# Multiplying and splitting one step ahead of layer 1, with the first factors in PSUM

**Trace summary.** One profiled execution on the slowest core, in us unless ns is written; L12 is line 12 of the kernel. 1 busy time (PEld: TensorE's weight loads), 2 busy tenths in 40 slices (PEclk: granted clock), 3 DMA queues, 4 the chain that ended last, 5 costly groups with the idle time before them and its releaser, 6 DMA issues.

```text
span 525.9 us, 6791 instructions
## 1 busy us (share of the span) xinstructions
PE 448.7 (85%) x2540; PEld 337.7 (64%) x2540; DVE 255.4 (49%) x263; ACT 178.8 (34%) x277; POOL 364.3 (69%) x316
## 2 busy tenths in 40 slices
PE   7956788887888888998878888898878888898897
PEld 7944465665666666666656666576646665576696
DVE  2054445556555555355456654255555555335400
ACT  1022322333334333234433334323433344323332
POOL 6777877788777777778777777788877778710000
PEclk9977777699979999899999999999999998999999
DMA  3188677776666646665655655565565645553000
GB/s 95 39 195 203 181 174 173 176 178 171 168 183 166 177 119 165 166 167 156 161 143 149 171 130 140 164 172 136 146 165 157 166 131 139 135 147 110 1 1 0
DMA packets 52395, 75.17 MB, mean 143 GB/s; under 512 B 14694, under 2 KB 32619, under 8 KB 52363
## 3 DMA queue, kind: packets, MB, share of 16 engines
q1 hardware_dynamic: 42378, 72.17, 49.2%
q0 software_dynamic: 9984, 2.58, 5.4%
HBM read 70.36 MB, written 4.34 MB: 142 GB/s over the span
## 4 chain that ended last, share of the span: by engine, by line
PE 46%; issue 11%; POOL 11%; DVE 10%; ACT 9%; DMA 6%; SPq 6%; ACTq 0%
POOL emb L290 10%; PE l_ps L358 8%; PE x_ps L312 8%; DVE low L545 6%; PE x_ps L308 5%; ACT high L445 5%; SPq L213 4%; PE prod_ps L344 4%; DMA rows<-extra 4%; PE x_ps L310 4%; PE x_ps L309 4%; PE mlp_ps L380 3%; PE x_ps L319 3%; DVE z L538 3%; ACT x L451 3%
## 5 line engine op out<-in xcount | busy, mean ns | idle before, releaser
L290 POOL DMA_INDIRECT emb<-in_tables,rows_at x288 | 333.8, 1159 | 87.7 <-issue 87.1
L538 DVE TENSOR_TENSOR z<-z,first 120x1024 f32<-120x1024 f32 (+1 forms) x128 | 138.5, 1090 | 87.7 <-DMA z<-rows 87.6
L545 DVE TENSOR_TENSOR low<-z,high 120x1024 fp32r<-120x1024 f32 (+1 forms) x96 | 100.4, 1046 | 142.8 <-ACT high L445 142.8
L308 PE MATMUL x_ps<-high,ws_h 120*128 120x512 f32 x160 | 79.9, 499 | 45.0 <-DVE low L545 43.3
L445 ACT CAST high<-z 120x1024 fp32r<-120x1024 f32 (+1 forms) x96 | 87.0, 906 | 25.5 <-DVE z L538 25.5
L358 PEld LDWEIGHTS l_ps<-prod,w_sb 128*128 128x128 f32 x624 | 78.2, 192 | 3.7
L358 PE MATMUL l_ps<-prod,w_sb 128*128 128x128 f32 x624 | 80.5, 275 | 0.0
L308 PEld LDWEIGHTS x_ps<-high,ws_h 120*128 120x128 f32 x160 | 33.1, 207 | 71.1 <-issue 41.7
L310 PE MATMUL x_ps<-low,ws_h 120*128 120x512 f32 x160 | 69.1, 432 | 0.0
L309 PE MATMUL x_ps<-high,ws_l 120*128 120x512 f32 x160 | 69.0, 431 | 0.0
L466 ACT COPY prod<-prod_ps 128x640 f32<-128x640 f32 x64 | 44.4, 693 | 71.8 <-PE prod_ps L344 71.8
(11 more groups left out here) (29 smaller groups left out, 223.2 us busy)
## 6 DMA issues: line engine op xcount, KB each, us to landing
z<-rows SPq DMA_DIRECT2D x96, 384.0 KB
z<-rows SPq DMA_DIRECT2D x96, 96.0 KB
first<-rows SPq DMA_DIRECT2D x32, 192.0 KB
z<-rows SPq DMA_DIRECT2D x32, 192.0 KB
emb<-in_tables,rows_at POOLq DMA_INDIRECT x288
rows<-emb SPq DMA_DIRECT2D x32, 72.0 KB
w_sb<-in_w SPq DMA_DIRECT2D x3, 640.0 KB
rows<-emb SPq DMA_DIRECT2D x32, 54.0 KB
```

The costliest lines, as they stand in the source:

```text
L290: pool.indirect_dma_start(emb[:, s % EMBS, j, :], None, tables, bass.IndirectOffsetOnAxis(ap=rows_at[:, g, at:at + 1].bitcast(U32), axis=0 ...
L308: nc.tensor.matmul(out_ps[:, :], ws_h[0:K, c, :], high[0:K, c, :], start=start, stop=False)
L538: nc.vector.tensor_tensor(z[0:K, s % ZS, at, :], z[0:K, s % ZS, at, :], first[0:K, s % ZS, :].unsqueeze(1).broadcast_to([K, n, COLS]), ALU ...
L545: nc.vector.tensor_tensor(low[0:K, at, :], z[0:K, s % ZS, at, :], high[0:K, at, :], ALU.subtract).then_inc(split_low, 1)
```

**Old kernel.**

| what | value |
|---|---|
| median of 3 runs | 524.59 us (524.07 to 527.87) |
| the profiled execution's own time | 527.86 us |
| its span | 525.9 us, mean granted clock 0.942 |
| PE busy | 448.7 us (85%) |
| POOL busy | 364.3 us (69%) |
| DVE busy | 255.4 us (49%) |
| ACT busy | 178.8 us (34%) |
| DMA packets, bytes | 52395, 75.17 MB |
| turning x, line 328, PE matmuls | x256, 36.1 us busy |
| transposing x1, line 319, PE matmuls | x128, 20.9 us busy |
| line 319's wait for ACT's copy of x1 | 21.0 us, 31 times |
| other gathers of POOL, line 281 | x24, 30.3 us busy, 9.6 us idle before them |
| from 238 to 302 us | PE busy 54.60 of 64.00 us, POOL 50.90 (x44), clock 1.00 |
| from 302 to 366 us | PE busy 56.88 of 64.00 us, POOL 50.90 (x43), clock 0.97 |
| from 430 to 494 us | PE busy 56.26 of 64.00 us, POOL 25.78 (x21), clock 0.97 |
| from 494 to 526 us | PE busy 28.95 of 32.00 us, POOL 0.00 |

**Computes.**

```python
# e: (1024, 39, 16)
def _cin(inputs, weights):                       # W0: (39*39, 128), W1: (39*128, 128)
    X0 = Xi = inputs
    res = []
    for W in weights:
        z = jnp.einsum('bmd,bnd->bdmn', X0, Xi)
        z = z.reshape(z.shape[0], z.shape[1], M0 * Xi.shape[1])
        Xi = jnp.einsum('bdp,po->bod', z, W)
        res.append(Xi)
    return jnp.sum(jnp.concatenate(res, axis=1), axis=-1)
h = jnp.concatenate([_cin(e, [W0, W1]), dense_ctx], axis=1)
h = jnp.maximum(h @ W_top1 + b_top1, 0.0)
h = jnp.maximum(h @ W_top2 + b_top2, 0.0)
y = h @ W_top3
```

**Change tried.**

- `high` has two buffers. ACT rounds step s+1, and DVE multiplies and splits it, while TensorE is in step s. DVE's `spread_x(s)` comes after the splitting of step s+1.
- Before a step's multiplications ACT copies `first` to a PSUM bank, `first_ps`, and DVE's multiplications read their first factor there. The bank is taken from the dense layers, which keep one of two while steps run.
- TensorE's order in a step is changed: the first piece of layer 1 comes before the transposes of `x1`.
- x is turned by four transposes against the identity in place of four float32 matmuls with `pick`. They write 126 columns each, of which DVE reads every third.
- Rows are read with one DMA per piece rather than two, over 126 partitions rather than 120 (the added ones have zero weights). The scratch in HBM has eight places rather than four, and the rows of the three extra fields are written once per group, four DMAs together.

```diff
-SCRATCH = 4
+SCRATCH = 2 * GROUP
-K = NM * BANDS
+FIELDS = 42
+K = FIELDS * BANDS
-SHARES = ((0, 32), (32, 40))
...
-        high = sb("high", [P, SPLIT_CHUNKS, COLS], F32R)
+        high = sb("high", [P, 2, SPLIT_CHUNKS, COLS], F32R)
-        x_ps = bank("x_ps", BLOCKS * NM)
+        x_ps = bank("x_ps", BLOCKS * K)
+        first_ps = bank("first_ps", COLS)
-        mlp_ps = [bank(f"mlp_ps{i}", 512) for i in range(2)]
+        mlp_ps = bank("mlp_ps", 512)
...
             def load(s):
...
-                for share in SHARES:
-                    load_rows(s, first[:, s % ZS, :], share, 0, 0, 1)
+                sp.dma_start(first[0:K, s % ZS, :], rows_of(s, 0, 0, 1)).then_inc(first_loaded[s % ZS], 16)
                 for piece, chunks in enumerate(PIECES):
-                    for share in SHARES:
-                        load_rows(s, z[:, s % ZS, chunks_of(piece), :].rearrange("p c e -> p (c e)"), share, CHUNKS,
-                                  chunks[0], len(chunks))
+                    sp.dma_start(z[0:K, s % ZS, chunks_of(piece), :].rearrange("p c e -> p (c e)"),
+                                 rows_of(s, CHUNKS, chunks[0], len(chunks))).then_inc(loaded[s % ZS][piece], 16)
...
             def turn_x(s):
-                pe.wait_ge(made, NP * s + 1)
+                pe.wait_ge(first_ready, s + 1)
...
-                    last = nc.tensor.matmul(x_ps[:, g * NM:(g + 1) * NM], first[0:K, s % ZS, g * P:(g + 1) * P],
-                                            pick[0:K, :], start=True, stop=True)
+                    last = nc.tensor.transpose(x_ps[:, g * K:(g + 1) * K], first[0:K, s % ZS, g * P:(g + 1) * P],
+                                               eye[0:K, 0:K])
...
             for s in range(STEPS):
+                layer1(s, 0)
                 if s:
                     turn_x1(s - 1)
                 fill(s, 0)
+                layer1(s, 1)
                 if s:
                     multiply_layers(s - 1, 0)
-                layer1(s, 0)
-                turn_x(s)
-                if s:
-                    multiply_layers(s - 1, 1)
-                layer1(s, 1)
                 fill(s, 1)
                 layer1(s, 2)
+                if s:
+                    multiply_layers(s - 1, 1)
+                turn_x(s)
                 fill(s, 2)
                 layer1(s, 3)
...
+            def copy_first(s):
+                act.wait_ge(first_loaded[s % ZS], 16 * (s // ZS + 1))
+                if s:
+                    act.wait_ge(made, NP * s)
+                nc.scalar.copy(first_ps[0:K, :], first[0:K, s % ZS, :]).then_inc(first_ready, 1)
             def round_high(s, piece):
                 act.wait_ge(made, NP * s + piece + 1)
-                if s:
-                    act.wait_ge(used, NP * (s - 1) + piece + 1)
+                if s >= 2:
+                    act.wait_ge(used, NP * (s - 2) + piece + 1)
...
             for s in range(STEPS):
                 if s:
                     copy_x1(s - 1)
                     copy_x1t(s - 1)
+                if s + 1 < STEPS:
+                    copy_first(s + 1)
+                    round_high(s + 1, 0)
+                    round_high(s + 1, 1)
                 end_fill(s, 0)
-                round_high(s, 0)
                 if s:
                     copy_prod(s - 1, 0)
-                round_high(s, 1)
+                if s + 1 < STEPS:
+                    round_high(s + 1, 2)
+                end_fill(s, 1)
                 if s:
                     copy_prod(s - 1, 1)
-                round_high(s, 2)
-                end_fill(s, 1)
...
                 nc.vector.tensor_tensor(z[0:K, s % ZS, at, :], z[0:K, s % ZS, at, :],
-                                        first[0:K, s % ZS, :].unsqueeze(1).broadcast_to([K, n, COLS]),
+                                        first_ps[0:K, :].unsqueeze(1).broadcast_to([K, n, COLS]),
                                         ALU.mult).then_inc(made, 1)
...
             def take_low(s, piece):
                 dve.wait_ge(split_high, SPLIT * s + piece + 1)
+                if s:
+                    dve.wait_ge(used, NP * (s - 1) + piece + 1)
...
-            for s in range(STEPS):
-                multiply_fields(s, 0)
-                multiply_fields(s, 1)
-                take_low(s, 0)
-                multiply_fields(s, 2)
-                take_low(s, 1)
-                multiply_fields(s, 3)
-                spread_x(s)
-                take_low(s, 2)
+            for s in range(STEPS + 1):
+                if s < STEPS:
+                    multiply_fields(s, 0)
+                    multiply_fields(s, 1)
+                    take_low(s, 0)
+                    multiply_fields(s, 2)
+                    take_low(s, 1)
+                    multiply_fields(s, 3)
+                    take_low(s, 2)
+                if s:
+                    spread_x(s - 1)
```

More of the change, by code:

```diff
@@ L72, in constants, with build @@
 def constants():
-    pick = np.zeros((P, NM), np.float32)
-    pick[BANDS * np.arange(NM), np.arange(NM)] = 1
     own = np.zeros((STRIPS, OWNERS, D, OWNERS), np.float32)
     own[:, range(OWNERS), :, range(OWNERS)] = 1
-    return np.eye(P, dtype=np.float32), pick, own.reshape(P, OWNERS)
-def build(nc, ids, tables, dense, w0a, w0b, w1, wt1, wt1d, wt2, wt3, b1, b2, eye_d, pick_d, own_d, x_d, out):
+    return np.eye(P, dtype=np.float32), own.reshape(P, OWNERS)
+def build(nc, ids, tables, dense, w0a, w0b, w1, wt1, wt1d, wt2, wt3, b1, b2, eye_d, own_d, x_d, out):
     with ExitStack() as ctx:
@@ L94, in build @@
         eye = sb("eye", [P, P])
-        pick = sb("pick", [P, NM])
         zero = sb("zero", [STEP, D])
@@ L123, in build, with top_bank @@
         x1_ps = [bank(f"x1_ps{i}", COLS) for i in range(2)]
-        x_ps = bank("x_ps", BLOCKS * NM)
+        x_ps = bank("x_ps", BLOCKS * K)
+        first_ps = bank("first_ps", COLS)
         prod_ps = bank("prod_ps", STRIPS, 512)
         l2_ps = bank("l2_ps", 512)
-        mlp_ps = [bank(f"mlp_ps{i}", 512) for i in range(2)]
+        mlp_ps = bank("mlp_ps", 512)
+        def top_bank(u, i):
+            alone = TOPS[u][1] is None and i % 2
+            return (first_ps if alone else mlp_ps)[:, 0:len(TOPS[u][0]) * GB]
         def top_columns(u):
@@ L146, in build @@
         written = sem("written")
+        extra_written = sem("extra_written")
+        first_loaded = [sem(f"first_loaded{i}") for i in range(ZS)]
+        first_ready = sem("first_ready")
         loaded = [[sem(f"loaded{i}_{j}") for j in range(NP)] for i in range(ZS)]
@@ L163, in build @@
         stored = sem("stored")
-        CONSTS = 3
-        WRITES = 3
+        CONSTS = 2
+        WRITES = 2
         W1_LOADS, W1_FIELDS = 4, 10
@@ L171, in chunks_of @@
             return slice(PIECES[piece][0], PIECES[piece][-1] + 1)
-        def loads_of(piece):
-            return len(SHARES) * (2 if piece == 0 else 1)
         def layer2_in(s):
@@ L192, in _, with write_extra @@
         def _(sp):
+            def write_extra(g):
+                sp.wait_ge(extra_gathered[g % 2], 16 * EXTRA * (g // 2 + 1))
+                for i in range(GROUP):
+                    sp.dma_start(x_d[(GROUP * g + i) % SCRATCH, MAIN:NF, :].rearrange("k (b e) -> b k e", e=D),
+                                 extra[i * STEP:(i + 1) * STEP, g % 2, :, :]).then_inc(extra_written, 16)
             def write(s):
@@ L196, in write @@
                 sp.wait_ge(gathered[s % EMBS], 16 * SLOTS * (s // EMBS + 1))
-                sp.dma_start(x_d[at, 0:MAIN, :].rearrange("f (a e) -> (f a e)", e=D).rearrange("(p e) -> p e", p=P),
+                sp.dma_start(x_d[at, 0:MAIN, :].rearrange("f e -> (f e)").rearrange("(p e) -> p e", p=P),
                              main).then_inc(written, 16)
@@ L200, in write, with rows_of @@
                              main[0:AGAIN_P, :]).then_inc(written, 16)
[L201 to L217, removed]
+            def rows_of(s, band, begin, count):
+                base = x_d[s % SCRATCH, begin:begin + 1, :]
+                return bass.AP(base.tensor, base.offset, [[COLS, FIELDS], [band * COLS, BANDS], [1, count * COLS]])
             def load(s):
                 sp.wait_ge(written, 16 * WRITES * (s + 1))
+                sp.wait_ge(extra_written, 16 * GROUP * (s // GROUP + 1))
                 if s == 0:
@@ L225, in load @@
                     sp.wait_ge(x_turned, s - ZS + 1)
-                for share in SHARES:
-                    load_rows(s, first[:, s % ZS, :], share, 0, 0, 1)
+                sp.dma_start(first[0:K, s % ZS, :], rows_of(s, 0, 0, 1)).then_inc(first_loaded[s % ZS], 16)
                 for piece, chunks in enumerate(PIECES):
-                    for share in SHARES:
-                        load_rows(s, z[:, s % ZS, chunks_of(piece), :].rearrange("p c e -> p (c e)"), share, CHUNKS,
-                                  chunks[0], len(chunks))
+                    sp.dma_start(z[0:K, s % ZS, chunks_of(piece), :].rearrange("p c e -> p (c e)"),
```

(86 more changed lines are left out.)

**Predicted.** POOL's gathers were taken to bound the kernel: 461 us less 43 us of stretch gives about 418, plus 64 us behind them 482, plus 3 us for unevenness 485 us; 80% range 468 to 509.

**Effect.** The kernel now needs 4.0% less time.

| | before | after |
|---|---|---|
| median | 526.23 us (4 runs) | 505.6 us (4 runs, 503.95 to 507.27) |
| ratio, 95% interval | | 0.9598 [0.9522, 0.9674] |
| the profiled execution's own time, and its span | 527.86 us, 525.9 us | 507.27 us, 505.4 us |
| PE busy | 448.7 us | 427.3 us |
| POOL busy | 364.3 us | 335.5 us |

The kernel became 4.0% faster, 20.6 us; the forecast was 485 us, a gain of some 40. Medians in this document are of all executions of a kernel, the ratios leave out those over 1.5% slower than its fastest.

A forecast was written before the change was run, and what follows sets the result against it.

The forecast's parts named there:

- two chains of nearly the same pace: Whole kernel: POOL's gathers with their issue take 461 us, TensorE is busy 448.7 us, side by side at almost the same pace.
- a PSUM operand frees the gathers: DVE's multiplications with `first` in PSUM no longer stretch POOL's gathers: 43 us less; stretching as before was the strongest no-gain case.
- POOL's pace alone sets the end: After the change TensorE alone would end near 447 us, so POOL decides: gathers end at about 418 us, kernel at 482.
- 43.3 us of waiting for the split: TensorE's wait inside the steps for DVE's `low`; splitting one step ahead removes nearly all of the 43.3 us.
- 21.0 us for ACT's copy of `x1`: TensorE's wait inside the steps; the first piece of layer 1 ahead of the transposes hides the 21.0 us.
- Turning x by transposes: On TensorE, transposes in place of the former turning of x save about 36.1 - 20.9 = 15 us.
- the excess beside the subtractions: Gather stretch beside DVE's subtractions of two SBUF operands; only the multiplications' 58%, 43 us of about 74 us, was to go.
- the same 64 us behind it: From POOL's end to the kernel's end: some 64 us before the change, taken as unchanged after it.
- One DMA per piece was to halve SyncE's issues: SyncE's row loads: one DMA per piece halves the issues; five per cent more bytes should not matter.
- DVE read PSUM a little more slowly: DVE's multiplications: reading PSUM is a little slower, but DVE is far from full; no size given.
- TensorE alone would end near 447 us: TensorE's chain without POOL's limit: 526 - 79 = 447 us after its waits and the turning of x shrink.
- the 3 us allowed: Added to 482 us for remaining unevenness, as steps with dense layers are bound by TensorE while POOL fills its buffers.

**Why the prediction was right, and where it failed.**

The forecast was 485 us with a range of 468 to 509, from three claims: that two chains of nearly the same pace, POOL's gathers and TensorE's steps, bound the kernel; that a PSUM operand frees the gathers; and that after the change POOL's pace alone sets the end. It was 505.6 us, inside the range by 3.4 us. The first two held, the third is the step that failed, and the size of the second was taken too large. That the time still lies in the range is owed to the range's width: in the working that gives 485 us nothing stands for the chain that was missed.

**The main cause of the gain** is that both chains were shortened together. With the first factor read from SBUF again, and all else changed, the kernel took 530.6 us, 1.0045 of the time before [1.0002, 1.0088]: POOL's last gather was back at 461.6 us. With the PSUM bank kept but multiplying and splitting back in the step that uses them, it took 520.8 us, 0.9854 [0.9798, 0.991]: the gathers ended at 421.7 us, but TensorE waited 57.5 us for the split and SyncE 69.7 us for TensorE to free a buffer of rows. Both together give 0.9598. What the transposes and the larger DMAs brought by themselves is not shown.

**The waits on TensorE.** The forecast had 43.3 us of waiting for the split and 21.0 us for ACT's copy of `x1` go. They went, to 11.9 and 1.8 us. A new wait of 48.3 us for ACT's copy of the products came, because that copy stands in order behind roundings of the next step, whose rows come late. Putting the copy first moved that wait elsewhere (40.9 us for `x1`, 31.7 us for the split) and left the time at 505.2 us: TensorE waits for data in the main. Turning x by transposes was to save 15 us; between 100 and 420 us it took 16.9 us for 24 steps against 22.3 us for 22, or 0.70 against 1.01 us a step, 10 us over 32 steps.

**The PSUM operand.** Multiplications that read one operand from PSUM do not hold a gather up: what gathers that began beside them took over 0.943 us, their excess, fell from 41.7 to 0.1 us, where the forecast had put 43. The Trainium skill ("SBUF — State Buffer", Who interferes with whom) says that a DVE instruction with at most one SBUF input, outside the two-port modes, does not contend with GpSimd; by that rule the 0.1 us was to be expected, and the trace agrees.

**How much sooner POOL ends: a term that was mis-sized.** The forecast took the last gather from 461 to 418 us; it ended at 433.1. The 43 us beside multiplications came back nearly whole (41.6), but the excess beside the subtractions, which the forecast kept as it was, rose from 26.5 to 39.1 us. That rise belongs to the new orders of the engines and not to the freed multiplications: with the PSUM operand and the orders of before it was 27 us, and the last gather ended at 421.7 us, close to the forecast. In the three kernels with the new order and the PSUM operand a gather held beside a subtraction lost 0.67 to 0.72 us on average, in the two with the old order 0.45 and 0.55. Why more gathers start early in a subtraction with the new order was not tested.

**That POOL's pace alone decides, with the same 64 us behind it: this is the step that failed.** When the subtractions too read one operand from PSUM (`low` then holds other values), POOL was free of hold-ups and ended at 393.9 us, but the kernel took 500.7 us, 5 us less. The third chain was SyncE's: it writes a step's rows, waits for them to land, issues the loads, and only then writes the next. In the changed kernel it goes round in 15.2 us on average up to step 8 and in 12.95 us behind it (loads at 143.99, 156.92 and 169.32 us; 13.5 to 14.0 us in most steps that also write the extra rows). Over the kernel it waits 136.8 us for its own writes of the embeddings, which are sent right behind the loads: at step 8 it is 7.5 us from the last write's issue to the next load, where before it was 3.7. The Trainium skill ("DMA: Bandwidth & Descriptors", Queues, rings and completion order) says that each DMA engine consumes a queue's descriptors in ring order; the longer landing behind a step's loads (7.6 to 8.0 us when the write followed them at once, 2.0 us when it followed 6.3 us later) agrees with that, and no run here put the write on another queue.

At step 8 of the changed kernel the loads were 20 us behind the gathers (144.0 against 124.4 us), and up to step 23 SyncE waited only 2.0 us for gathers: there POOL did not decide. From step 24 on it waited 28.8 us for them, so the end was POOL's again, which is why freeing the gathers brought only 5 us. With the next step's rows written ahead of the loads, on top of the free gathers, the kernel took 477.8 us, 0.9031 [0.898, 0.9081]. In that kernel TensorE is busy for 91.4 of the 93 us from 340 to 433 us, so it is close to its own limit there.

**One DMA per piece was to halve SyncE's issues.** It brought them from 6.7 to 4.2 us a step, and at step 8 the landing wait took it back. The forecast counted neither that wait nor the place of the write in the order. It also had DVE read PSUM a little more slowly; a multiplication took 1085 ns against 1090.

**The tail.** The forecast kept the 64 us from the last gather to the end; it is 72 us. In 430 to 494 us TensorE is busy all the time, where before it was for 56.3 of these 64 us: it has more left to do when the last rows come. It falls behind at the start, where in the first 140 us it is busy for 95.5 us, before for 110.8, and ACT's copy of the first step's `x1` starts 8.4 us later (51.5 against 43.1 us). That TensorE alone would end near 447 us, as the forecast had it, no run tested.

```profile
430.00:494.00 64.00, 64.00 (x397) 49.08 (x396) 19.45 (x20) 22.53 (x40) 2.49 (x3) 0.97 0.22 68
```

(Columns: the stretch, its length, busy time and instructions of PE, PE's weight loads, DVE, ACT and POOL, the granted clock, DMA share, GB/s.) The forecast's miss in its own terms: POOL's end 15 us later, the work behind it 8 us longer, less the 3 us allowed.

What stays open: what the loop alone costs the changed kernel. Freeing the gathers alone brought 5 us; writing ahead alone made it slower (512.0 to 522.4 us in four executions), since it tied a step's loads to the next step's gathers; both brought 28. A loop whose wait is gone without that tie was not run.

**What to carry to other kernels.**

Where two chains have one pace, look for a third before summing: here SyncE's waits were in the trace before, 73.8 us for its own writes and 124.4 us for gathers. In the steps where it hardly waited for a gather its round took 12.2 to 13.3 us (loads at 141.55, 153.72, 166.99 and 179.25 us), as long as the 13 us a step at which the forecast had POOL go (418 us for 32 steps). For each chain that a change frees, ask what the next one's period would be with no wait for it (write, landing, issue), and take the longest. When a change also moves the operations that hold a queue up, read the hold-up again with the new order. An engine that only issues DMAs is a chain too when it waits for a landing between issues: its order decides whether a small transfer stands behind large ones.

**What the hardware showed that was not expected.**

- A gather held up by a DVE operation of two SBUF operands ends some 0.82 us after that operation's end: the subtraction ran from 244.99 to 246.21 us, the gather from 245.06 to 247.03. In the changed kernel this distance was 0.80 to 0.83 us for all 58 gathers held beside subtractions. A multiplication from PSUM that ran from 246.12 us beside the gather did not lengthen it further. Over the trace no gather took more than 2.0 us.
- With the subtractions themselves unchanged, the orders of TensorE, ACT and DVE alone moved what gathers lost beside them between 27 us (old orders) and 39.1 us (new ones), both with the multiplications' operand in PSUM.
- With one operand in PSUM a multiplication takes 1085 ns, with both in SBUF 1090 ns in the kernel before and 1092 ns in the changed kernel with only that operand put back: the PSUM read costs nothing here.
- In the first steps neither free gathers nor the write ahead moved the loads by itself: step 8's went out at 141.6 us before, at 144.0 in the changed kernel and with free gathers, at 143.3 with the write ahead, at 144.0 to 146.5 in the other variants; with the write ahead and free gathers together at 134.1.
